# Expert loop: ScalarE's copy of the first factor and the row loads change places, and the last two scatters move among the second pass's centrings

## What was changed

On ScalarE the copy of the next tile's first factor moves from the start of a tile to the place between the second Gelu and `weigh`. The loads of rows 0 and 1 move from behind the second Gelu to the start of the tile, those of rows 2 and 3 from behind the third Gelu to behind the second, ahead of the copy. On GpSimd the scatters of the last two tiles leave the end of the loop and the place behind the second pass's first centring; their four halves now stand behind the second to the fifth centring. The centrings wait for one step less of the row statistics.

```diff
 # GpSimd: scatter() is split into pick() and scatter_half(), and
+            def scatter_late(n):
+                if n in (1, 2, 3, 4):
+                    q, h = NQ - 2 + (n - 1) // 2, (n - 1) % 2
+                    if h == 0:
+                        pick(q, q % 2)
+                    scatter_half(q, q % 4, h)
...
                                            ALU.subtract).then_inc(s_cen, 1)
-                        if g == 1 and first and k == 0:
-                            scatter(NQ - 1, (NQ - 1) % 4)
                         if k == 0 and not tile_start(i, g) and not (g == 1 and first):
                             place_decays(i)
+                        if g == 1:
+                            scatter_late(u - 2 * NK)
...
-                if isinstance(q, int) and q in (NQ - 3, NQ - 1):
-                    p = {NQ - 3: q - 2, NQ - 1: q - 1}[q]
-                    scatter(p, p % 4)
+                if isinstance(q, int) and q == NQ - 3:
+                    scatter(q - 2, (q - 2) % 4)
...
             pool.wait_ge(s_dn, 4 * NQ)
-            pool.wait_ge(s_dv, 2 * DV_STATS)
+            pool.wait_ge(s_dv, 2 * DV_STATS - 1)
             centres(1)
...
 # ScalarE
             def tile(q, m, first, rows):
-                if is_in(q, NQ - 1):
-                    stage_up(q + 1)
+                def rows2(i0):
+                    for i in range(i0, i0 + 2):
+                        load2((q - ROW0) * LR2 + i, i, (q - ROW0) * 2 + i // 2)
+                if rows:
+                    rows2(0)
                 for b in range(4):
-                    if b == 2 and not first:
-                        for h in range(2):
-                            weigh(q - 1, (m + 3) % 4, h)
+                    if b == 2:
+                        if rows:
+                            rows2(2)
+                        if is_in(q, NQ - 1):
+                            stage_up(q + 1)
+                        if not first:
+                            for h in range(2):
+                                weigh(q - 1, (m + 3) % 4, h)
                     wait(act, s_up, 4 * q + b + 1)
                     wait(act, s_dn, 4 * q + b - 1)
                     act.activation(...)                     # the Gelu of b
-                    if rows and b in (1, 2):
-                        for i in range(2 * b - 2, 2 * b):
-                            load2((q - ROW0) * LR2 + i, i, (q - ROW0) * 2 + i // 2)
                     if b == 2 and is_in(q, NQ - 1):
                         turned(q + 1)
```

More of the change, by code:

```diff
@@ L534, in place_decays, with pick @@
                 pool.tensor_copy(dst, src).then_inc(s_wd, 1)
-            def scatter(q, m):
-                k = m % 2
+            def pick(q, k):
                 at = q * 2 if isinstance(q, int) else pool.snap(q * 2)
@@ L543, in scatter, with scatter_half @@
                 hold(pool, s_pk, q + 1, s_const)
-                for h in range(2):
[L545 to L549, removed]
+            def scatter_half(q, m, h):
+                k = m % 2
+                hold(pool, s_ys, 2 * q + h + 1, s_const)
+                pool.indirect_dma_start(
+                    out=o_tok[0:T], out_offset=bass.IndirectOffsetOnAxis(ap=pick_s[:, 2 * k + h:2 * k + h + 1], axis=0),
+                    in_=route_o(m, h), in_offset=None,
+                    bounds_check=T - 1, oob_is_err=False, compute_op=ALU.add).then_inc(s_s[2 * k + h], 16)
+            def scatter(q, m):
+                pick(q, m % 2)
+                for h in range(2):
+                    scatter_half(q, m, h)
+            def scatter_late(n):
[4 more added lines that the diff above has]
+                    scatter_half(q, q % 4, h)
             def tile_start(i, g):
```

## The computation

```python
x = x + attn(layernorm(x))        # a causal convolution along each of 512 channels:
#   q = 1 - sigmoid(delta)*sigmoid(alpha);  k[d, l] = sum_n p*beta*gamma*scale * q**l
#   attn = irfft(rfft(xt, 2L) * rfft(k, 2L))[..., :L] + x * omega
x = x + ffn(layernorm(x))         # only as many rows as the tokens of the expert layer:
#   for each expert e:  h  = gelu(xr @ w1A[e].T @ w1B[e])
#                       ye = h @ w2A[e].T @ w2B[e],  kept where the row was sent to e
#   y = zeros(T, 512).at[tok].add(weight * ye)
```

## Baseline

| | |
|---|---|
| median of 3 runs | 1189.68 us (1185.82 to 1190.81) |
| the profiled execution's own time | 1191.09 us |
| its span | 1189.3 us |
| TensorE busy (matmul) | 932.4 us, 78% |
| VectorE busy | 821.7 us, 69% |
| ScalarE busy | 787.7 us, 66% |
| GpSimd busy | 596.5 us, 50% |
| data moved | 288.02 MB, mean 242 GB/s |

### Profiler output for the unedited kernel

One profiled execution on the slowest core, in us unless ns is written; L12 is line 12 of the kernel. 1 busy time (PEld: TensorE's weight loads), 2 busy tenths in 40 slices (PEclk: granted clock), 3 DMA queues, 4 the chain that ended last, 5 costly groups with the idle time before them and its releaser, 6 DMA issues. The chain is left out here.

```text
span 1189.3 us, 33219 instructions
## 1 busy us (share of the span) xinstructions
PE 932.4 (78%) x11452; PEld 751.0 (63%) x11452; DVE 821.7 (69%) x1360; ACT 787.7 (66%) x1151; POOL 596.5 (50%) x674
## 2 busy tenths in 40 slices
PE   2760788848868688999999999999978888486782
PEld 1540676737757566777777777776756777475672
DVE  6877897948869424566666676767648889496791
ACT  3872897949969544556565655555567989497690
POOL 4434885838664225565656555655654333132330
PEclk9995898979979898999999999999998989799796
DMA  7998977999999895999999999989748599999976
GB/s 263 385 402 285 232 158 202 284 267 285 273 291 317 230 262 134 275 252 268 253 252 219 219 215 222 213 222 226 174 114 214 116 251 269 272 284 257 294 185 153
DMA packets 358346, 288.02 MB, mean 242 GB/s; under 512 B 59368, under 2 KB 305800, under 8 KB 357762
## 3 DMA queue, kind: packets, MB, share of 16 engines
q1 hardware_dynamic: 314178, 211.88, 66.9%
q0 software_dynamic: 19520, 36.26, 15.4%
q10 hardware_dynamic: 24576, 38.94, 9.9%
HBM read 197.41 MB, written 100.61 MB: 251 GB/s over the span
## 5 line engine op out<-in xcount | busy, mean ns | idle before, releaser
L1430 PE MATMUL ps<-xn,wb 128*128 128x128 f32 x2048 | 277.7, 292 | 0.0
L565 POOL TENSOR_TENSOR cen<-xb,mean 128x512 f32<-128x512 f32 x128 | 143.4, 1121 | 255.5 <-DVE state L1232 154.4
L1430 PEld LDWEIGHTS ps<-xn,wb 128*128 128x128 f32 x2048 | 252.5, 201 | 17.6 <-issue 3.3
L1028 ACT ACTIVATE cen<-ps 128x1024 f32<-128x1024 f32 x156 | 155.7, 1023 | 141.2 <-PE ps L1525 138.9
L1205 DVE TENSOR_TENSOR xn<-cen,rstd 128x1024 f32<-128x1024 f32 x128 | 175.4, 1370 | 56.4 <-POOL cen L565 44.2
L1417 PE MATMUL ps<-xn,near 128*32 128x128 f32 x2048 | 87.7, 291 | 156.9 <-DVE xn L1205 110.3
L1525 PE MATMUL ps<-carry,wb 64*128 64x256 f32 x1248 | 168.0, 398 | 30.4 <-DVE carry L1278 21.9
L1540 PE MATMUL ps<-cen,xn 128*64 128x128 f32 x2496 | 167.6, 276 | 0.6 <-ACT cen L1028 0.3
L1417 PEld LDWEIGHTS ps<-xn,near 128*32 128x32 f32 x2048 | 52.8, 114 | 180.3 <-issue 77.9
L1540 PEld LDWEIGHTS ps<-cen,xn 128*64 128x64 f32 x2496 | 139.4, 137 | 40.7 <-issue 25.3
L1216 DVE TENSOR_TENSOR xb<-xb,ps 128x1024 f32 (+1 forms) x128 | 153.0, 1195 | 9.7 <-PE ps L1442 9.7
(11 more groups left out here) (173 smaller groups left out, 1229.1 us busy)
## 6 DMA issues: line engine op xcount, KB each, us to landing
out<-xb SPq DMA_DIRECT2D x100, 512.0 KB, 6.5
xb<-L_attn_x SPq DMA_DIRECT2D x96, 512.0 KB
xb<-L_attn_x SPq DMA_DIRECT2D x32, 1024.0 KB, 10.4
xb<-L_attn_x ACTq DMA_DIRECT2D x128, 256.0 KB
wb<-L_ffn_w_B SPq DMA_DIRECT2D x78, 256.0 KB
wide<-taps_d SPq DMA_DIRECT2D x62, 256.0 KB, 5.6
out<-xb SPq DMA_DIRECT2D x32, 256.0 KB, 4.5
dk<-decay_d SPq DMA_DIRECT2D x62, 128.0 KB
```

What stands on the lines that cost most here:

```text
L565: pool.tensor_tensor(cen[:, k, 0:QB // 2].rearrange("p b r d -> p r b d"), unit_view(pool, g, i, k)[:, :, 0:UC // 2] .rearrange("p r (b d) ...
L1028: act.activation(act_h[:, b % 2].rearrange("p f t -> p (f t)"), ps[:, 2 * (b % 2):2 * (b % 2) + 2, :].rearrange("p a t -> p (a t)"), ACT.G ...
L1430: ins = pe.matmul(ps[:, QB * k + b, d * P:(d + 1) * P], wb[:, h, k * QB + b, d, :], xn[:, k, 2 * b + d, :], start=(b > 0 and d == 0), stop ...
```

## A guess before measuring

TensorE's queue was taken to set the expert loop's pace, and GpSimd to end last at the passage to the second pass. The sum was 1189.7 + 12 (copy) - 6 (passage), about 1196 us; range 1181 to 1208 us.

## On the chip

The edit cost 0.67% of the run time.

The changed kernel takes 1196.81 us (median of 16 runs, 1189.48 to 1209.27) against 1188.07 us of the kernel before in the same comparison (16 runs, 1184.62 to 1190.81). The ratio is 1.0067, with a 95% interval of 1.0049 to 1.0086: about 8 us slower. One run of the 16, at 1209.27 us, was slow and is left out of the ratio.

The account below looks back on a forecast made before the run.

Parts of the forecast that it names:

- the late weighings: Expert loop, ScalarE: the moved copy and its column's loading push the weighings, which release TensorE's turning, by about 0.42 to 0.6 us.
- The size: Expert loop: the copy's new place adds 0.3 to 0.35 us per tile to TensorE's path, about 12 us over 38 tiles.
- The idle time ahead of the weighings: ScalarE, between the second Gelu and the weighings: the 0.24 us gap absorbs some 0.2 us of the push.
- the earlier row loads lie off the path: Expert loop: loading rows earlier saves VectorE a wait, but this was read as off the path; no time counted.
- The passage: Passage to the second pass, where GpSimd ends last: moving both scatters saves some 6 us net.
- The first half: Passage: with both scatters moved, the first normalization comes about 3.5 us sooner, the second 6 to 8 us sooner.
- what the halves of the scatters take back: Passage: four scatter halves between centrings, and the wait for the first scatter to land, give back part; net some 6 us.

## Afterwards

### Why the prediction was right

The prediction's total, 1196 us and slightly slower, held against 1196.81. Its main step, the late weighings, was right. But two of its terms were wrong in size and one was missing, and they nearly cancelled: that the total fits so closely is luck.

The main cause of the slowdown is the copy's place ahead of the weighings. With the copy moved alone the kernel took 1210.5 us, about 20 us more than before; with the whole change but the copy behind the weighings it took 1173.7 us, about 23 us less than the changed kernel. The prediction had this step right: the weighings release the turning, and a copy ahead of them makes TensorE wait, 1.13 us ahead of the turning in the tile that was read.

The size was too small. The prediction put 0.3 to 0.35 us per tile on the path, 12 us in all. Alone the copy's move made the turning start 0.73 us later, and the tile was 12.53 us instead of 11.80. The prediction counted 0.42 us of copying and at most 0.2 us for loading the column of the expert. The engine stood idle 0.72 us between the second Gelu and the copy, because this loading, which used to happen in idle time at the start of the tile, now begins only when ScalarE has issued the row loads. The idle time ahead of the weighings did absorb some 0.2 us, as forecast: from the end of the second Gelu to the weighings it is 1.04 us instead of 0.24, and the weighings start 0.85 us later in the mean. With each gather held, where the second Gelu covers the loading, the copy's place cost only 4 us (1195.06 against 1190.89).

That the earlier row loads lie off the path was wrong. Moved alone they made the kernel about 6 us faster, 1183.49 us with a ratio of 0.9943 (0.9916 to 0.9970). With the copy's move they did more: the changed kernel is some 12 to 14 us below the kernel with the copy alone, and the scatters account for 1 or 2 us of that. There the gathered rows came later, VectorE waited 62.4 us for them between 500 and 820 us of the span, and GpSimd's next gather mostly slipped behind the start of the rank product that it had overlapped. The time from the rank product to the next tile then fell from 2.57 to 1.65 us on average. Holding each gather behind the rank product, with the row loads in their old place, took the kernel with the moved copy from 1210.5 to 1195.06 us, so the gather's time is enough to give that part back. It is no gain in itself: the same hold in the kernel before left it at 1190.89 us, no difference that can be told.

The passage was to save 6 us net; its edits alone gave 1188.02 us, a ratio of 0.9985 (0.9968 to 1.0002). The first half was right: measured from the last tile's copy, the second normalization came 7.6 us sooner. But the prediction had too little for what the halves of the scatters take back. GpSimd waited 3.96 us for the first scatter to land before it could prepare the second, the centrings behind it were late, and by the tenth normalization 1.0 us of 7.6 was left.

The parts do not quite add. By their ratios they are 20 us for the copy, 7 less for the rows and 2 less for the scatters, which makes 11; the changed kernel lost 8. The 3 us between are within what the four intervals leave open, so that this rest is the gathers is not shown by the times. It is the reading of the tiles: in 27 tiles the move of the copy alone added 0.73 us to each and that of the rows took off 0.11, and together they added 0.20.

### What to carry to other kernels

Before work is put into a gap of an in-order engine, look at what stands right behind it and who waits for that: 0.42 us of copying that nobody needed for 4 us more cost some 20 us ahead of an operation that released the busiest engine, and no wait for it was seen behind that operation. Count with the copy what its queue has to do first (here a register's load behind two DMA issues), and whether that is covered by other work: where it was, the same place cost 4 us. When parts of a change are timed alone, expect that they do not add: a transfer that moves can shift another engine's work onto or off the path.

### What the runs showed of the hardware

While GpSimd issued a gather of two transfers, TensorE's products mostly reached the other engines late. In the kernel before, the rank product's matmuls are recorded as ending at 660.26 and VectorE, idle for 1.45 us, starts on the result only at 661.75, while the issues run from 658.62 to 661.19. The recorded ends of matmuls are modelled, so whether the product ended late or only its signal came late cannot be told. With every gather held until the rank product had ended, the same way took 1.14 us from the product's start in all 27 tiles instead of 2.57, and the next tile's `up` products were late instead, 2.30 us from their start to the first Gelu where it had been 1.25. That moving the gather moves the lateness is shown; what in it does so is open. The overlap alone does not fix it: in one tile of the changed kernel the issue began 0.55 us ahead of the rank product, as before, and the product was not late (1.14 us). SyncE's loads of the next weights are issued in the same microseconds, but they alone do not do it: with the gather held they still begin 0.27 us into the rank product, and it is not late in any of the 27 tiles.

The end of a gather's issue says nothing of its data. The Trainium skill's page "Perfetto Trace Analysis" states, in "DMA Instruction — SWDGE (GPSIMD)", that the profiled end is when the descriptors have been generated, not when the data has moved. The trace of the changed kernel agrees: an issue that ended at 653.99 had its rows taken by VectorE only at 659.44, after a wait for the DMA.
